# Attention scores of a two-layer decoder: zero-padded queries against four 32-row tiles of TensorE

**Profiler page.** One profiled execution on the slowest core, in us unless ns is written; L12 is line 12 of the kernel. 1 busy time (PEld: TensorE's weight loads), 2 busy tenths in 40 slices (PEclk: granted clock), 3 DMA queues, 4 the chain that ended last, 5 costly groups with the idle time before them and its releaser, 6 DMA issues. The chain is left out here.

```text
span 1175.4 us, 21592 instructions
## 1 busy us (share of the span) xinstructions
PE 999.6 (85%) x6968; PEld 808.8 (69%) x6969; DVE 624.9 (53%) x1326; ACT 430.6 (37%) x1016; POOL 235.8 (20%) x350
## 2 busy tenths in 40 slices
PE   4888749999999808999996699999956999999577
PEld 2444328888887707999995588899943777777354
DVE  4999925776665512121210466776743666665322
ACT  1344404445444401111110244444423656565421
POOL 2666620000000450000001211111112232321100
PEclk9999958999999558999998799999987999999755
DMA  4991021111110011010121411111000000000001
GB/s 153 326 376 45 18 97 30 26 25 37 25 25 22 1 71 36 33 31 31 31 67 49 87 32 28 28 35 32 18 17 10 11 7 10 7 3 1 1 23 49
DMA packets 46024, 57.48 MB, mean 49 GB/s; under 512 B 8789, under 2 KB 36693, under 8 KB 45977
## 3 DMA queue, kind: packets, MB, share of 16 engines
q1 hardware_dynamic: 42472, 47.89, 13.5%
q0 software_dynamic: 2640, 7.21, 1.9%
q10 hardware_dynamic: 864, 1.77, 0.4%
HBM read 36.04 MB, written 12.34 MB: 41 GB/s over the span
## 5 line engine op out<-in xcount | busy, mean ns | idle before, releaser
L847 PEld LDWEIGHTS a_p_s<-a_k_t,a_q_pad 128*128 128x128 f32 x1024 | 131.6, 196 | 8.1 <-DMA a_q_pad<-a_q_t 3.9
L847 PE MATMUL a_p_s<-a_k_t,a_q_pad 128*128 128x128 f32 x1024 | 133.4, 280 | 2.9 <-DMA a_q_pad<-a_q_t 2.9
L707 ACT ACTIVATE a_prob<-a_prob 128x512 f32<-128x512 f32 x128 | 80.9, 632 | 114.1 <-DVE a_prob L767 114.1
L764 DVE TENSOR_REDUCE a_smax<-a_p_s 128x4 f32<-128x512 f32 x128 | 87.7, 685 | 35.1 <-PE a_p_s L847 35.1
L1260 PE MATMUL e_p_h<-e_xs_t,e_w_now 128*128 128x128 f32 x736 | 106.2, 291 | 0.0
L1260 PEld LDWEIGHTS e_p_h<-e_xs_t,e_w_now 128*128 128x128 f32 x736 | 98.0, 194 | 4.5
L767 DVE TENSOR_TENSOR a_prob<-a_p_s,a_smax 128x512 f32<-128x512 f32 x128 | 88.5, 691 | 8.2
L1209 DVE COPY e_w_now<-w 128x2048 f32 x23 | 28.1, 1227 | 113.5 <-PE e_p_h L1260 89.1
L836 PE MATMUL a_p_qk<-a_in_t,attention_weights 128*128 128x128 f32 (+1 forms) x512 | 86.6, 304 | 0.0
L1194 ACT ACTIVATE e_hidden_t<-e_p_h 128x512 f32<-128x512 f32 x46 | 27.5, 597 | 154.6 <-PE e_p_h L1260 154.6
L1245 PE MATMUL e_p_y<-w,e_hidden_t 128*128 x368 | 83.2, 379 | 0.0
(11 more groups left out here) (274 smaller groups left out, 2068.5 us busy)
## 6 DMA issues: line engine op xcount, KB each, us to landing
w<-in_w_w SPq DMA_DIRECT2D x16, 1024.0 KB, 13.1
a_q_pad<-a_q_t SPq DMA_DIRECT2D x128, 64.0 KB
tokens_by_expert<-l_zero SPq DMA_DIRECT2D x23, 128.0 KB, 4.2
e_xs<-tokens_by_expert SPq DMA_DIRECT2D x23, 128.0 KB, 2.0
experts_output<-e_y POOLq DMA_DIRECT2D x23, 128.0 KB, 2.0
x<-in_x_seq SPq DMA_DIRECT2D x4, 512.0 KB, 6.0
x_by_sequence<-x SPq DMA_DIRECT2D x16, 128.0 KB, 1.7
x<-x_by_sequence SPq DMA_DIRECT2D x4, 512.0 KB, 6.2
```

Source lines behind the costliest of these rows:

```text
L707: nc.scalar.activation(prob[:, i, :], prob[:, i, :], ACT.Exp).then_inc(exp_ready, 1)
L764: nc.vector.tensor_reduce(smax[:, :, i], sc, AX.X, ALU.max).then_inc(max_ready, 1)
L847: t = nc.tensor.matmul(p_s[i][:, j * P:(j + 1) * P], q_pad[:, i, parity, half, :], k_t[:, st.slot(2), half, :], start=cross, stop=True, sk ...
```

**Timings so far.**

- median of 3 runs: 1182.1 us
- lowest, highest: 1176.66, 1183.62 us
- span of the profiled execution: 1175.4 us
- mean granted TensorE clock: 0.904
- TensorE busy: 999.6 us, 85%
- VectorE busy: 624.9 us, 53%
- ScalarE busy: 430.6 us, 37%
- GpSimd busy: 235.8 us, 20%
- score matmuls (line 847): 1024 records, 133.4 us busy
- VectorE maximum and subtraction (lines 764 and 767): 87.7 and 88.5 us busy
- steady stretch of the cross stage, 250 to 350 us: TensorE busy 100.00 us, VectorE 67.67, ScalarE 48.11
- stretch of the layer 1 stage, 725 to 800 us: TensorE busy 72.85 of 75 us, VectorE 52.55, ScalarE 33.77

**Task.**

```python
q = split_heads(x @ Wq + bq)
k = split_heads(context @ Wk + bk)
v = split_heads(context @ Wv + bv)
scale = 1.0 / np.sqrt(D_HEAD)
scores = jnp.einsum('bhqd,bhkd->bhqk', q, k) * scale
attn = jax.nn.softmax(scores, axis=-1)
out = jnp.einsum('bhqk,bhkd->bhqd', attn, v)
out = out.transpose(0, 2, 1, 3).reshape(B, S, D_EMBED)
return out @ Wo + bo
```

**Modification.** The padded copy of the queries, its zeroing and its DMAs are gone, with the semaphores for them. The queries get a second buffer. Each score matmul reads only its strip's 32 partitions of queries and keys. The loops are turned: heads j outermost, strips i innermost, all four strips in one go ahead of the input transposes. In layer 1 the four window matmuls stand ahead of all scores.

```diff
-        q_t = sb("q_t", [P, 2, 2, P])
-        q_pad = sb("q_pad", [P, STRIPS, 2, 2, P])
+        q_t = sb("q_t", [P, 2, 2, 2, P])
...
-            sp.wait_ge(pad_zero, 1)
-
-            def work(st):
-                if st.has(1):
-                    n = st.n(1)
-                    hold(sp, q_copied, n + 1)
-                    after(sp, s_ready, STRIPS * n)
-                    for i in range(STRIPS):
-                        rows = slice(32 * i, 32 * i + 32)
-                        sp.dma_start(q_pad[rows, i], q_t[rows]).then_inc(q_placed, 16)
...
-            nc.gpsimd.memset(q_pad[:], 0.0).then_inc(pad_zero, 1)
...
                     dve.wait_ge(qk_ready, n + 1)
-                    after(dve, q_placed, 16 * STRIPS * n)
+                    after(dve, s_ready, STRIPS * (n - 1))
                     for parity in range(2):
 
-                        t = nc.vector.tensor_scalar(q_t[:, parity], halves(p_qk[:, 0:D]),
+                        t = nc.vector.tensor_scalar(q_t[:, s, parity], halves(p_qk[:, 0:D]),
...
-                def score(i):
-                    for j in range(4):
-                        if j == 0 and not cross:
+                def scores():
+                    s = st.slot(2)
+                    if not cross:
+                        for i in range(STRIPS):
                             nc.tensor.matmul(halves(p_s[i][:]), k.const16("ident"), k.const16("window").unsqueeze(
                                 1).to_broadcast([P, 4, P]), start=True, stop=False, skip_group_check=True)
+                    for j in range(4):
                         half, parity = j // 2, j % 2
-                        t = nc.tensor.matmul(p_s[i][:, j * P:(j + 1) * P], q_pad[:, i, parity, half, :],
-                                             k_t[:, st.slot(2), half, :], start=cross, stop=True,
-                                             skip_group_check=not cross)
-                    t.then_inc(s_ready, 1)
+                        for i in range(STRIPS):
+                            rows = slice(32 * i, 32 * i + 32)
+                            t = nc.tensor.matmul(p_s[i][:, j * P:(j + 1) * P], q_t[rows, s, parity, half, :],
+                                                 k_t[rows, s, half, :], start=cross, stop=True,
+                                                 skip_group_check=not cross)
+                            if j == 3:
+                                t.then_inc(s_ready, 1)
 
                 if st.has(2):
                     n = st.n(2)
-                    pe.wait_ge(q_placed, 16 * STRIPS * (n + 1))
                     pe.wait_ge(k_copied, n + 1)
                     after(pe, pt_copied, 3 * n)
                     after(pe, pt_moved, n)
-                    score(0)
-                    score(1)
+                    pe.nop(nofuse=True)
+                    scores()
...
-                if st.has(2):
-                    score(2)
-                    score(3)
```

More of the change, by code:

```diff
@@ L626, in softmax_attention @@
             sem("in_ready"), sem("in_copied"), sem("qk_ready"), sem("q_copied"), sem("k_copied"))
-        pad_zero, q_placed = sem("pad_zero"), sem("q_placed")
         pvt_copied, turned_back = sem("pvt_copied"), sem("turned_back")
@@ L669, in work @@
                         token_loaded[s], 16)
-            pipeline(sp, N, 1, work)
+            if cross:
+                pipeline(sp, N, 1, work)
         @block.gpsimd
```

**Outcome.** The edit cost 2.7% of the run time.

The changed kernel took 1215.7 us (median of 4 runs, 1205.4 to 1228.9) against 1181.0 us before: a ratio of 1.0268, 95% interval 1.0231 to 1.0305. It is slower. The ratio leaves out the longest execution, which lies over 1.5% above the fastest; the quotient of the medians is 1.029. The profiled execution is this longest one, 1228.9 us with a span of 1227.2 us at a mean clock of 0.850, so its sums are somewhat larger than the typical ones.

The account below looks back on a forecast made before the run. TensorE was taken as the bound in the steady steps of both per-head stages. The terms -13 + 4 + 3 + small gains were summed to about -5 us, giving 1178 us, range 1160 to 1196.

Parts of the forecast that it names:

- The scores get cheap: Both per-head stages: a step's 32 score records go from 3.9 us to 1.16 us, 88 us over 32 steps.
- The projections start where they did: Cross stage: strip 0 is ready at 1.16 us instead of about 0.98, so the projections' start does not move.
- TensorE waits instead of working, at no price: Wait for the input copies: TensorE idles about 1.5 us a step, so almost none of the 88 us is gained.
- The small terms: Query DMA waits, cross stage start, layer 1 period, mode switches and small gains, together about -5 us.
- DMA waits: Waits of TensorE for the query DMAs disappear, a gain of 10.6 us in 8 times.
- an earlier start: Start of the cross stage: waits for the query DMAs go there likewise, a gain of some 3 us.
- a longer period in layer 1: Layer 1, window matmuls first: period near 12.95 us against 12.44, up to 0.5 us in about nine steps, 4 us lost.
- -13, +4 and +3: The sum's terms in us: -13 for DMA waits gone, +4 for layer 1's longer period, +3 not assigned to a place.
- small gains: Last item of the sum, a further saving given neither a place nor a size.
- switches between tile modes: Where the two tile modes switch in a step: a few tenths a step, said to come on top.
- 0 to 0.1 us a step of the cross stage: Cross stage, after the projections' start: the rest of the step is unchanged, 0 to 0.1 us a step.
- The strongest way to the other side: Tiles overlap poorly, 0.07 us a record: strip 0 about 1.1 us later in 32 steps, near 1210 us; slower by over 1%: 0.17.

**Why the prediction was wrong.**

The main cause of the slower time is the granted clock of TensorE. Taking 2.7 us of score work out of each step left TensorE idle for 2.0 to 2.2 us in the wait for the input copies, and after that its clock fell to half in most steps. With 4 matmuls that serve nothing put into that wait, the changed kernel took 1165.7 us instead of 1215.7, at a mean clock of 0.903 instead of 0.850: the fallen clock costs about 50 us (47 by the ratios to the kernel before, 0.987 and 1.0268).

- **The scores get cheap: right.** The forecast was 32 records in 1.16 us, from the neighbouring 32-column matmuls; measured 1.17 us.
- **The projections start where they did: right.** They start 3.85 us after the scores instead of 4.0, as they wait for a copy behind the first strip's exponential, and a step with the clock up took 12.82 us against 12.76 us before. The reduction of a strip out of PSUM takes 0.69 us in both kernels. The Trainium skill, in "TensorEngine Tiling (Array Packing)", section "PSUM Bottleneck", says that tiling speeds up TensorE but not the evacuation of PSUM; the trace agrees.
- **TensorE waits instead of working, at no price: this is the step that failed.** The forecast had the wait at 1.5 us and counted it as zero. It was 2.0 to 2.2 us, 63.9 us in all, and four projection records behind it took up to 1.17 us instead of 0.66. Steps with the fallen clock took up to 17.5 us, not 12.8. Price and length both failed: what a wait of 1.5 us would have done to this kernel was not measured, but waits of 1.55 to 1.67 us in layer 1 of the old kernel, with 10 of 16 score matmuls left out, left the clock at 1.00. That a longer idle stretch does it without any 32-row tile was shown on the old kernel: with the same 10 of 16 left out, and 1.8 to 1.9 us idle a step in the cross stage, it took 1200.2 us at a mean clock of 0.872 (0.73 over those steps), and with 6 of 16 left out, and 1.0 us idle there, 1168.5 us at 0.901.
- **The small terms: sized too low on the gain.** The forecast summed DMA waits, an earlier start and a longer period in layer 1 to about -5 us. Its terms as written, -13, +4 and +3, give -6, and the small gains beside them would make that larger. The 3 us of cost stand on no row, whether they are meant for the switches between tile modes ("a few tenths a step") or for the 0 to 0.1 us a step of the cross stage. No run shows such a cost: the cross stage's steps with the clock up took 12.71 to 12.82 us against 12.76. With the clock held by the 4 filler matmuls the ratio is 0.987, some 15 us less than before. In that run the first scores of the cross stage start 5.7 us earlier (172.16 against 177.83; forecast 3), its 15 steps take 189.80 us against 192.66, and those of layer 1 189.66 against 195.39. What the cross stage gains it gains in its first step, 11.37 us long. The layer 1 steps alternate between 12.6 and 12.96 us where 12.95 was forecast for all.
- **The strongest way to the other side: near in time, wrong in mechanism.** About 1210 us was given for tiles that overlap poorly, at 0.07 us a record. They overlap well, at 0.037 us, and the 1215.7 us came from the clock. That the two times lie close together is chance.

The old loop had strips 2 and 3 in the wait. They did real work there, but the time was free anyway; what they gave was a steady TensorE. The change removed just that.

**What to carry to other kernels.**

Before taking work out of TensorE, ask which wait it fills and what the clock does with the hole: on TensorE an idle stretch inside a dense loop can cost more than the work did, though it is off every chain of waits. Look at the mean duration of instructions that the change did not touch (398 ns against 304 ns here) and at the granted clock over a single step, before explaining a slow stage by dependencies. If a hole can't be closed by moving real work into it, partly filling it is a cheap test of whether the clock is the cause.

**What the runs showed of the hardware.**

- Idle stretches of 0.9 to 1.3 us in each step of 12.5 to 12.8 us left the clock at 1.00 in the cross stage, and so did 1.55 to 1.67 us in steps of about 11.9 us in layer 1. In the cross stage, 1.8 to 1.9 us brought it to 0.73 as the mean of the eight steps from 253.4 to 386.5 us (old kernel, 10 of 16 score matmuls left out), and 2.1 to 2.2 us to 0.80 from 180 to 340 us (changed kernel). These are the lengths of this loop; how the chip weighs them was not measured, and as a shorter stretch was always a smaller idle share too, the runs do not tell which of the two counts.
- Matmuls on 32 of 128 rows, one after another on the same rows, did not hold the clock: with 3.4 us of them a step and no idle time it was 0.87 in the cross stage and the kernel took 1255.7 us. Four at a time on different rows, 1.17 us a step with a wait of 1.2 us, it was 1.00. Whether the rows in use, the rate of work, or both count is open.
- In the kernel with serial 32-row scores 16 of the 32-row records took 1.71 us where the padded 128-row ones took 1.95 us.
